# Output projection: second and third column blocks by token tile, weight pieces in ranges of sixteen

**Trace summary.** How to read it: one execution, slowest core, us unless ns; L and a number is a source line. 1 busy time by engine, 2 the same in 40 slices (tenths; PEclk the granted TensorE clock), 3 DMA queues, 4 the chain that set the end, 5 groups by cost and what they waited for, 6 DMA issues and landing times.

```text
span 4017.0 us, 57685 instructions; the slowest of 8 cores (3999.3 to 4017.0 us)
## 1 busy us (share of the span) xinstructions
PE 3841.3 (96%) x21640; PEld 2007.1 (50%) x21972; DVE 1373.8 (34%) x2421; ACT 674.8 (17%) x1494; POOL 1093.7 (27%) x898
## 2 busy tenths in 40 slices
PE   5889999999999999999999999999999999988699
PEld 5775444444444444444444444445665666644343
DVE  4431012122233233232332332335666666650210
ACT  3331111111101001001000010023333333330000
POOL 3003333332111111111111111114565555672221
PEclk8999999999999999999999999999999999999898
DMA  7213334444222222222222222154766666786742
GB/s 188 77 52 76 79 78 107 111 111 83 37 43 37 38 38 37 43 37 37 42 37 37 42 36 39 27 162 97 129 121 129 126 120 128 133 164 143 190 114 81
DMA packets 423809, 342.34 MB, mean 85 GB/s; under 512 B 325104, under 2 KB 343536, under 8 KB 421488
## 3 DMA queue, kind: packets, MB, share of 16 engines
q1 hardware_dynamic: 370768, 214.35, 22.9%
q0 software_dynamic: 52768, 124.29, 16.9%
HBM read 318.06 MB, written 42.99 MB: 90 GB/s over the span
## 4 chain that ended last, share of the span: by engine, by line
PE 86%; SPq 3%; DMA 3%; POOL 3%; issue 2%; DVE 1%; ACT 1%; DVEq 0%; POOLq 0%; ACTq 0%
PE pb L703 11%; PE pb L717 11%; PE pb L716 11%; PE pb L702 11%; PE pb L598 8%; PE pb L599 8%; PE pb L600 8%; SPq L365 3%; PE pb L807 3%; PE pb L808 3%; PE pb L809 3%; POOL heap L548 3%; DMA heap<-wpr 1%; PE pb L760 1%; PE pb L762 1%
## 5 line engine op out<-in xcount | busy, mean ns | idle before, releaser
L598 PE MATMUL pb<-heap 128*128 128x512 bf16 (+2 forms) x2860 | 808.3, 300 | 18.2 <-DVE heap L1023 12.4
L599 PE MATMUL pb<-heap 128*128 128x512 bf16 (+2 forms) x2860 | 808.1, 300 | 1.1
L600 PE MATMUL pb<-heap 128*128 128x512 bf16 (+2 forms) x2846 | 802.4, 299 | 1.1
L703 PE MATMUL pb<-heap 128*128 128x512 bf16 x2048 | 776.4, 379 | 4.4
L717 PE MATMUL pb<-heap 128*128 128x512 bf16 x2048 | 776.4, 379 | 4.3
L702 PE MATMUL pb<-heap 128*128 128x512 bf16 x1965 | 744.8, 379 | 1.1 <-DVE heap L960 1.1
L716 PE MATMUL pb<-heap 128*128 128x512 bf16 x1967 | 745.5, 379 | 0.0
L548 POOL TENSOR_SCALAR heap<-heap 128x256 bf16<-128x256 f32 (+7 forms) x128 | 406.9, 3179 | 325.9 <-DVE heap L1046 180.2
L1004 DVE TENSOR_TENSOR heap<-heap,pb 128x512 f32<-128x512 f32 x480 | 324.3, 685 | 342.8 <-PE pb L717 342.6
L500 POOL TENSOR_TENSOR heap<-heap 128x512 bf16<-128x512 f32 x128 | 147.9, 1156 | 970.9 <-DVE heap L993 970.9
L598 PEld LDWEIGHTS pb<-heap 128*128 128x128 bf16 x2880 | 284.1, 99 | 167.8 <-issue 19.9
(11 more groups left out here) (111 smaller groups left out, 3790.0 us busy)
## 6 DMA issues: line engine op xcount, KB each, us to landing
heap<-w POOLq DMA_DIRECT2D x128, 512.0 KB, 6.2
heap<-wdq SPq DMA_DIRECT2D x48, 384.0 KB, 3.8
heap<-xall SPq DMA_DIRECT2D x16, 1024.0 KB, 6.1
heap<-wpr SPq DMA_DIRECT2D x64, 256.0 KB, 3.3
heap<-wcq SPq DMA_DIRECT2D x24, 512.0 KB, 4.1
heap<-wdq POOLq DMA_DIRECT2D x48, 192.0 KB, 4.4
qD<-heap POOLq DMA_DIRECT2D x32, 256.0 KB, 4.8
heap<-qD SPq DMA_DIRECT2D x32, 256.0 KB, 3.6
```

What stands on the lines that cost most here:

```text
L598: e.matmul(o, wh, xh, start=first, stop=False)
L599: e.matmul(o, wh, xl, start=False, stop=False)
L600: return e.matmul(o, wl, xh, start=False, stop=last)
L703: i = e.matmul(o, w1_t(c, kc), xn(1, kc, 512 * hf, 512), start=False, stop=(kc == 15))
```

**Starting point.**

| what | value |
|---|---|
| three runs | 4012.4, 4457.1, 4539.0 us (median 4457.1) |
| the profiled execution | 4018.6 us |
| its span, slowest core | 4017.0 us |
| granted TensorE clock of the 8 cores, mean | 0.981 to 0.991 |
| TensorE busy | 3841.3 us (96%) |
| VectorE, ScalarE, GpSimd busy | 1373.8, 674.8, 1093.7 us |
| chain that ended last | TensorE 86% |
| the projection's three product lines on the chain | 3% each |

**Reference program.**

```python
xn = _layernorm(x, axis=-1)
out = jnp.einsum('bhqk,bhkd->bhqd', probs, v)           # attention, 16 heads of 128
out = out.transpose(0, 2, 1, 3).reshape(b, s, h * d_v)
s = out @ w_proj                                        # 2048 x 2048
g = _silu(_L0_ffn_ref(xn, W1, W2))
x = x + s * g
```

**Modification.** In the second and third column blocks TensorE goes through the token tiles one after the other, sixteen heads each, as it already did in the fourth. Piece 16 nt + kc counts as used when the last token tile has used it. On SyncE, GpSimd and VectorE the pieces handled ahead of the evictions of block 0 end at 25 in place of 35, of block 1 at 41 in place of 51, of block 2 at 57 in place of 63, and the last six come ahead of block 3's. Weights, buffers, banks and the number of instructions of each kind stay.

```diff
@@ sync_prog
-            for n in range(26 if nt == 0 else 20 + 16 * nt, min(64, 36 + 16 * nt)):
+            for n in range((26, 26, 42, 58)[nt], (26, 42, 58, 64)[nt]):
                 wload(e, J_PR + n)
@@ gpsimd_prog
-            for n in range(18 if nt == 0 else 20 + 16 * nt, min(64, 36 + 16 * nt)):
+            for n in range((18, 26, 42, 58)[nt], (26, 42, 58, 64)[nt]):
                 piece(n)
@@ tensor_prog
-        for nt in range(1, 3):
-            for kc in range(16):
-                p_wait(16 * nt + kc)
-                for tt in range(8):
-                    if kc == 0:
-                        e.wait_ge(ym_d, 8 * (nt - 1) + tt + 1)
+        for nt in range(1, 4):
+            for tt in range(8):
+                e.wait_ge(ym_d, 8 * (nt - 1) + tt + 1)
+                for kc in range(16):
+                    if tt == 0:
+                        p_wait(16 * nt + kc)
                     i = PJ(nt, kc, tt)
-                if kc < 15:
-                    i.then_inc(pr_kc, 1)
-        for tt in range(8):
-            e.wait_ge(ym_d, 16 + tt + 1)
-            for kc in range(16):
-                if tt == 0:
-                    p_wait(48 + kc)
-                PJ(3, kc, tt)
+                    if tt == 7 and kc < 15:
+                        i.then_inc(pr_kc, 1)
```

**Predicted.** The prediction took TensorE to set the end in the last 300 us, with only waits moving. Two new 10 us delays less 2 us gave +18 us on 4012.4 us: 4030 us, between 4010 and 4052 us.

**Outcome.** The kernel now needs 0.74% more time.

The change made the kernel slower by 0.74%: the ratio of the undisturbed times is 1.0074, 95% interval 1.0045 to 1.0104, or +29.7 us (18 to 42 us) on 4012.4 us. The undisturbed times are 4039.9, 4041.3 and 4042.3 us, against 4010.3 and 4012.4 us before. The median of the five timed runs is 4520.2 us (4457.1 us before), because in most of them the four cores of one die had a lower clock; such runs are left out of every comparison here, with either program.

A forecast was written before the change was run, and what follows sets the result against it.

The forecast's parts named there:

- TensorE would keep its work and only its waits would move: In the last 300 us, where TensorE sets the end, the work is the same before and after; only waits can move.
- the old wait of 42.5 us: TensorE's wait at the second block's start, behind evictions queued after pieces up to 35; forecast traded for an equal one.
- new delays at blocks 2 and 3: New waits in the third and fourth blocks: six pieces asked for only after the last eviction, 20 us against 10.4 us.
- 10 us twice: At the third and fourth blocks, six late pieces take 20 us against 10.4 us for a token tile: 10 us each.
- +20 - 2, or +18 us: The forecast's sum of changes in the waits, put on the undisturbed time of 4012.4 us.
- the 9 us estimated: At the third and fourth blocks: last eviction, its addition, three issues and a landing behind a store and two loads.
- the "- 2" of block 1: Second block's term in the sum: -2 us, with piece 31 estimated at about 3757 and the end at about 3831.
- its unlikely case: Each new gap drops the clock to 0.61 for the rest of two blocks: some 106 us, 4140 us; slower 0.03.
- the time would stay within 2%: Forecast outcome for the whole kernel's time, given a chance of 0.96.

**Why the prediction was right or wrong.**

The main cause of the measured slowdown of 29.7 us is a queue order that the token-tile order cannot hide (blocks are counted 0 to 3). The last six weight pieces of blocks 2 and 3 stand behind the previous block's last eviction, its addition, its store and its tile loads, and a block that goes by token tile wants all sixteen within its first 10.4 us. Block 2 lengthened by 15.5 us and block 3 by 13.8 us. With nothing changed but these six pieces put ahead of the last eviction, the waits at the two block starts fell from 8.1 to 11.2 us down to 0.8 to 4.7 us, and the kernel stood at 1.0027 times before (1.0016 to 1.0038) in place of 1.0074.

- The forecast that TensorE would keep its work and only its waits would move was right for the number of products. It left out that the products themselves run slower around a wait: 0.43 us each at a granted clock of 0.50, against 0.22 us at 1.00.
- The forecast that the old wait of 42.5 us would be traded for an equal one in the same block was right. It is now 10.8 us for the first eviction and 31.9 us for pieces. The forecast had the last piece that this block lacked ready 76 us after the last eviction of the attention stage; it came after 75 to 83 us, median 79. So the block's end, forecast 2 us earlier than before, came 2.8 us later. With these six pieces taken ahead of the gate tiles the block's end came 22.5 us earlier, which shows that their place behind the block 0 traffic brought the wait back.
- The forecast of new delays at blocks 2 and 3, with the six pieces behind the last eviction as their cause, was right in the mechanism. That the waits in the trace sum to about 10 us each, the very number of the forecast, is luck: the forecast meant by it the whole lengthening of a block, and TensorE spends part of that lengthening on slow products between the waits.
- The step that failed is the size of this term in the sum, "10 us twice" in "+20 - 2, or +18 us". The blocks lengthened by 15.5 and 13.8 us. The six pieces were ready 22.4 and 22.2 us after the last eviction, not 20: the first took 11.6 and 11.7 us for the 9 us estimated, while the six took 10.7 us for 11.0. The last piece's own three products, 0.65 us, weren't counted. This makes 12.6 and 12.4 us of delay where the forecast had 9.6, rounded to 10. The clock, which the forecast put at nothing here, adds a median of 2.4 and 1.3 us: on core 1 the granted clock was still 0.50 when the sixth piece came at block 2, and the next 12 products took 4.9 us in place of 2.6 us. At block 3 the same core was back at 1.00 by then and had its pieces 2 us sooner, and the block lengthened by 12.0 us in place of 16.3 us. The remaining 0.5 and 0.1 us are not assigned. The other part of the miss in the sum is the "- 2" of block 1, which was +2.8.
- The profile before had a warning of the clock, a mean of 0.61 in the stretch of the old wait. The forecast used it only for its unlikely case, in which the clock stays down for a whole block at a cost of 106 us. That did not come: on core 1 the clock was back at 1.00 16 us after the end of the gap at block 2.
- The level of the forecast, 4030 us with a range of 4010 to 4052 us, was built on the lowest time before, 4012.4 us. The range holds the three undisturbed times, 4039.9 to 4042.3 us; it doesn't hold the median of the five timed runs, 4520.2 us.
- That the time would stay within 2% was right, by the interval of 1.0045 to 1.0104.

The two halves of the change, each alone: with the new ranges alone the kernel took 4009.1 us in its one undisturbed run, the time of before, as 26.8 us won at block 1 were given back by a block 3 that was 27.2 us longer. With the new order alone it took 1.0084 times before (1.0055 to 1.0112). So the order by token tile is the half that costs, and it also hid the gain that the ranges had at block 1. The 42.5 us that the earlier evictions were to free were there to be had in part, 26.8 us, but only for a block that uses its pieces slowly, by head, ten pieces lasting 52 us.

None of the kernels measured was faster than the one before. What is left between before and the kernel with six pieces ahead of the last eviction, 4.1 us by the stages, was not taken apart. The two repairs, six pieces ahead of the last evictions and six ahead of the gate loads, were not run together. Their gains by the stages, 27.7 and 23.4 us of 350.2 us, would leave 299 us against 318.4 us before if they add up, which is an estimate that no run shows.

**What to carry to other kernels.**

Moving an eviction ahead of a prefetch on the same in-order queues moves the wait only if the consumer's next pieces aren't needed sooner than they can come: count how long the pieces in hand last in the consumer's loop order (here 52 us by head, 6.5 us by token tile) against the refill (here 11 to 12 us to the first piece behind one tile's traffic, 31.7 us behind a block's, then some 2 us a piece). If a few pieces are short, put them in the queue ahead of the last eviction, as soon as their buffers come free. And price a gap by the instant at which the last missing piece is ready, not by the sum of the waits in the trace: here the waits were 8.1 to 11.2 us and the blocks grew by 11.9 to 16.5 us, of which the lower clock after the last piece was 0.1 to 3.0 us.

**What the runs showed of the hardware.**

In the profiled execution of the kernel before, cores 2 and 3 ran the last block at a lower clock: it took 95.1 and 94.2 us, against 82.9 us on the other six cores. These are the windows of busy time, core 3:

```profile
3900.00:3940.00 40.00, 40.00 (x187) 18.11 (x185) 6.61 (x10) 0.00 (x0) 12.37 (x10) 1.00 0.54 171
3940.00:4000.00 60.00, 60.00 (x231) 24.94 (x230) 3.46 (x5) 0.00 (x0) 6.32 (x5) 0.82 0.06 22
```

There is no gap, TensorE is busy throughout, and still the clock goes from 1.00 to 0.82 near 3940 and the products from 0.21 to 0.26 us. This is neither of the two levels, 0.50 and 1.00, seen around the waits. The Trainium skill, page "TensorE: Matmul & The Clock Gate", Part 1, tells of a peak-current limiter that takes a whole die to 13/16 of the clock (0.8125) when three of its cores run dense matmuls. The level agrees with the 0.81 and 0.82 here. The reach does not: cores 0 and 1 of the same die show 1.00 from 3940 to 4000 while running the same block, and the eight cores had a mean clock of 0.981 to 0.991 over the kernel. No core of the profile after is at this level in its last block. What brought it on is not shown.

The two profiled spans differ by only 21.4 us (4017.0 and 4038.4 us), while the undisturbed times differ by 29.7 us and the stages by 31.8 us, because the profiled execution before, 4018.6 us, was itself slower than the undisturbed 4012.4 us. The low clock is only a part of this. It cost core 2 some 12 us, but core 0, which kept 1.00 in the last block, spanned 4015.6 us all the same: it had finished the attention stage at 3690.0, and core 2 at 3680.8. The comparison by stage takes medians of the eight cores; in the kernel before, block 3 took 82.9 us on six of them.
